# Stacked key terms of a cross-attention: copies with the dim outermost, and queries turned ahead of the wait for the keys

## The edit

The order of the 96 stacked rows changes from term by term (`t r`) to dim by dim (`r t`). Each copy writes partitions `term`, `term + 6`, ... instead of 16 neighbouring ones; its size and its source are as before. `q2_terms` gets its two inner axes exchanged, so that VectorE and ScalarE write it with a stride of six elements. The mask that selects a head is now a matter of the first or second 48 rows and is built by three short GpSimd instructions into `side`. The wait for the key copies moves behind three `stack_queries` and `cross_values(5)`.

```diff
-        q2_terms = sb("q2_terms", [P, NP, TERMS, PAIR], BF16)
+        q2_terms = sb("q2_terms", [P, NP, PAIR, TERMS], BF16)
+        side = sb("side", [P, 2])
...
-                        sp.dma_start(Kx[term * PAIR:(term + 1) * PAIR, :, 0:S],
+                        sp.dma_start(Kx[term:term + (PAIR - 1) * TERMS + 1:TERMS, :, 0:S],
                                      scr_k[part].rearrange("(p r) n -> r p n", r=PAIR)).then_inc(k_stacked, 16)
...
+            nc.gpsimd.memset(side[:], 1.0).then_inc(side_step, 1)
+            pool.wait_ge(side_step, 1)
+            nc.gpsimd.affine_select(out=side[:, 0:1], in_=side[:, 0:1], compare_op=ALU.is_ge, fill=0.0,
+                                    base=QK_ROWS // 2 - 1, pattern=[[0, 1]], channel_multiplier=-1).then_inc(side_step, 1)
+            nc.gpsimd.affine_select(out=side[:, 1:2], in_=side[:, 1:2], compare_op=ALU.is_ge, fill=0.0,
+                                    base=-(QK_ROWS // 2), pattern=[[0, 1]], channel_multiplier=1).then_inc(side_step, 1)
...
-                                   q2_terms[:, p].rearrange("p t r -> p (t r)"), ident_bf[:], start=True, stop=True)
+                                   q2_terms[:, p].rearrange("p r t -> p (r t)"), ident_bf[:], start=True, stop=True)
...
-            pe.wait_ge(k_stacked, 16 * TERMS)
             stack_queries(0)
             stack_queries(1)
             stack_queries(2)
             cross_values(5)
+            pe.wait_ge(k_stacked, 16 * TERMS)
...
-                nc.scalar.activation(q2_terms[:, :, first + 1:first + 1 + others, :],
-                                     q2_terms[:, :, first:first + 1, :].to_broadcast([P, NP, others, PAIR]),
+                nc.scalar.activation(q2_terms[:, :, :, first + 1:first + 1 + others],
+                                     q2_terms[:, :, :, first:first + 1].to_broadcast([P, NP, PAIR, others]),
...
+            act.wait_ge(side_step, 3)
...
-                                         scale=col[0:QK_ROWS, SIDE_MASK + s:SIDE_MASK + s + 1]).then_inc(qx_act, 1)
+                                         scale=side[0:QK_ROWS, s:s + 1]).then_inc(qx_act, 1)
...
-            part = [q2_terms[:, :, Q_PART.index(i), :] for i in range(3)]
+            part = [q2_terms[:, :, :, Q_PART.index(i)] for i in range(3)]
...
+            dve.wait_ge(side_step, 3)
             dve.wait_ge(qx_made, 1)
...
-                                        col[0:QK_ROWS, SIDE_MASK + s:SIDE_MASK + s + 1], None, ALU.mult).then_inc(qx_dve, 1)
+                                        side[0:QK_ROWS, s:s + 1], None, ALU.mult).then_inc(qx_dve, 1)
```

More of the change, by code:

```diff
@@ L290, in build @@
         warm_ready = sem("warm_ready")
-        const_step, fold_step, ident_ready, consts_ready, cols_ready = (
-            sem(n) for n in ("const_step", "fold_step", "ident_ready", "consts_ready", "cols_ready"))
+        const_step, fold_step, side_step, ident_ready, consts_ready, cols_ready = (
+            sem(n) for n in ("const_step", "fold_step", "side_step", "ident_ready", "consts_ready", "cols_ready"))
         ln_stats, ln_mean, ln_var, ln_rstd, ln_done = (
```

## The computation

```python
x = x + _L0_attn_ref(_layernorm(x), ...)                       # causal self-attention with pruning, 16 heads of 8
x = x + _L0_xattn_ref(_layernorm(x), ctx_1024, ctx_1024, ...)  # below
x = x + _L0_ffn_ref(_layernorm(x), ...)                        # 8 routed and 2 shared experts

def _L0_xattn_ref(Q, K, V, Wq, bq, Wk, bk, Wv, bv, Wo, bo):    # Q 4x256x128, K and V 4x1601x128
    q, k, v = proj(Q, Wq, bq), proj(K, Wk, bk), proj(V, Wv, bv)  # 16 heads of dim 8
    scores = jnp.einsum('bhqd,bhkd->bhqk', q, k) / np.sqrt(Dk)
    attn = jax.nn.softmax(scores, axis=-1)
    out = jnp.einsum('bhqk,bhkd->bhqd', attn, v)
    ...
```

## The kernel as it stood

| what | value |
|---|---|
| time, median of 3 runs | 116.86 us (116.25 to 118.96) |
| profiled execution: its own time | 116.13 us |
| profiled execution: span of the slowest core | 114.1 us (cores 112.1 to 114.1) |
| busy: PE, PEld, DVE, ACT, POOL | 93.6, 58.4, 71.8, 59.3, 28.1 us |
| chain that ended last, largest parts | PE 50%, DMA 22% (copies into `Kx` 18%) |
| copies into `Kx`, six of 400.2 KB | 15.5 us from issue to landing, median |
| wait of `stack_queries` (L672) for these copies | 5.4 us |

### One profiled run, no edit

The page is one execution under the profiler, slowest core; times in us unless marked ns, Lnnn a source line. Parts: engine busy times, 40 slices in busy tenths (PEclk is TensorE's granted clock), DMA queues, the critical chain, the costliest instruction groups (busy, mean ns, idle before and its releaser), DMA issues.

```text
span 114.1 us, 2403 instructions; the slowest of 8 cores (112.1 to 114.1 us)
## 1 busy us (share of the span) xinstructions
PE 93.6 (82%) x923; PEld 58.4 (51%) x923; DVE 71.8 (63%) x188; ACT 59.3 (52%) x126; POOL 28.1 (25%) x60
## 2 busy tenths in 40 slices
PE   5999899869999770195888999999899979696861
PEld 2346448546666550262365855656476545464451
DVE  0443889977746572049998889898857701017671
ACT  4015066866784223063554567576755786851570
POOL 2073999960000068031121301011010100001100
PEclk9999999999999998559999999999999999999999
DMA  3989934399999999100000000000000000000000
GB/s 73 206 251 269 282 157 163 125 170 124 122 123 118 115 116 117 19 0 0 0 0 0 6 0 0 9 0 0 6 0 0 6 0 0 0 6 0 3 0 23
DMA packets 2715, 7.43 MB, mean 65 GB/s; under 512 B 400, under 2 KB 912, under 8 KB 2576
## 3 DMA queue, kind: packets, MB, share of 16 engines
q1 hardware_dynamic: 2560, 7.27, 33.8%
q10 hardware_dynamic: 144, 0.01, 0.1%
HBM read 5.99 MB, written 1.30 MB: 64 GB/s over the span
## 4 chain that ended last, share of the span: by engine, by line
PE 50%; DMA 22%; DVE 12%; ACT 9%; issue 4%; DVEq 0%; ACTq 0%
DMA Kx<-scr_k 18%; PE p_y L746 12%; PE p_s L719 10%; PE p_mx L688 7%; DVE set_max L1144 6%; PE p_mx L490 6%; ACT probs L956 5%; DMA scr_k<-k_part 5%; ACT k_part L875 2%; PE p_s L553 2%; PE p_w L759 1%; PE p_w L702 1%; PE p_mx L746 1%; DVE q_head L1024 1%; PE p_w L838 1%
## 5 line engine op out<-in xcount | busy, mean ns | idle before, releaser
L956 ACT ACTIVATE probs<-p_s 128x512 f32<-128x512 f32 (+2 forms) x57 | 30.0, 559 | 16.5 <-PE p_s L719 16.4
L1144 DVE TENSOR_REDUCE set_max<-p_mx 128x1 f32<-128x802 f32 x32 | 30.6, 989 | 5.0 <-PE p_mx L688 4.8
L719 PE MATMUL p_s<-Qx,Kx 128*128 128x256 bf16 (+3 forms) x117 | 19.6, 263 | 3.8 <-ACT probs L956 2.7
L688 PE MATMUL p_mx<-Kx,Qx 128*128 128x401 bf16 x64 | 16.7, 349 | 1.2 <-DVE set_max L1144 1.1
L719 PEld LDWEIGHTS p_s<-Qx,Kx 128*128 128x128 bf16 (+1 forms) x117 | 8.9, 99 | 12.7 <-ACT probs L956 6.6
L746 PE MATMUL p_y<-probs,Vx 128*32 128x128 f32 (+1 forms) x392 | 14.3, 268 | 0.0
L746 PEld LDWEIGHTS p_y<-probs,Vx 128*32 128x32 f32 (+1 forms) x392 | 11.4, 110 | 2.8 <-issue 2.3
L471 POOL CAST xmax_cols<-xmax 128x2 bf16<-128x2 f32 (+1 forms) x9 | 1.7, 192 | 34.0 <-DVE xmax L1153 34.0
L490 PE MATMUL p_mx<-warm 128*128 128x512 bf16 x20 | 8.3, 556 | 1.2 <-DVE warm L1014 1.2
L905 ACT ACTIVATE sprobs<-raw,smin 128x256 f32<-128x256 f32 x16 | 7.2, 502 | 2.8 <-DVE smin L1066 2.7
L875 ACT ACTIVATE k_part<-p_mx,col 128x1024 bf16<-128x1024 f32 (+1 forms) x6 | 5.4, 931 | 4.2 <-PE p_mx L512 4.1
(11 more groups left out here) (215 smaller groups left out, 145.7 us busy)
## 6 DMA issues: line engine op xcount, KB each, us to landing
Kx<-scr_k SPq DMA_DIRECT2D x6, 400.2 KB, 15.5
w<-in_w_all SPq DMA_DIRECT2D x1, 1220.0 KB, 14.0
scr_k<-k_part SPq DMA_DIRECT2D x3, 400.2 KB, 3.7
ctx_sb<-in_ctxT SPq DMA_DIRECT2D x1, 800.5 KB, 7.3
mask<-in_masks SPq DMA_DIRECT2D x1, 576.0 KB, 9.8
rowb<-in_row_bias SPq DMA_DIRECT2D x1, 324.0 KB, 11.6
w<-in_w_all SPq DMA_DIRECT2D x1, 320.0 KB, 4.0
xin<-in_x SPq DMA_DIRECT2D x1, 192.0 KB, 3.7
```

The lines of the kernel that those rows point to most:

```text
L688: mm = pe.matmul(p_mx[:, 2 * (idx % 2) + i, 0:PIECE], Qx[:, p, s, :], Kx[:, p, k0:k0 + PIECE], start=True, stop=True)
L719: mm = pe.matmul(p_sc[n % 2][0:rows, j * width:(j + 1) * width], Kx[:, p, c * P:c * P + rows], Qx[:, p, heads[0]:heads[-1] + 1], start=Tru ...
L956: nc.scalar.activation(probs[0:rows, n % PROBS, 0:width], p_sc[n % 2][0:rows, 0:width], ACT.Exp).then_inc(exp_ready, 1)
L1144: nc.vector.tensor_reduce(set_max[:, p % 2, n // 2, n % 2:n % 2 + 1], p_mx[:, 2 * (idx % 2):2 * (idx % 2) + 2, 0:PIECE], AX.XY, ALU.max).t ...
```

## Measured

The edit cost 3.2% of the run time.

| | before | after |
|---|---|---|
| time, median of 4 runs | 117.91 us (116.25 to 119.89) | 120.11 us (119.18 to 120.75) |
| ratio after / before | | 1.032, 95% interval 1.023 to 1.041: slower |
| profiled execution: its time, its span | 116.13, 114.1 us | 119.18, 117.5 us |

The ratio leaves out executions taken as disturbed: it sets 116.25 and 116.86 us of before against 119.88, 120.35 and 120.49 us of after, while the two medians in the table are only 1.9% apart. What follows is read core by core, because in the profiled execution of after two cores end much later than the others.

What follows compares the result with a forecast made beforehand. The prediction took the copies into `Kx` as the bound, with TensorE idle 5.38 us for them. Earlier query turns (4.0 us) and a clock that stays up (0.6 us) gave 116.9 - 4.0 - 0.6 = 112.3 us, range 111.3 to 114.6.

Steps and rivals of the forecast that it cites:

- Later stages follow the shift: Stages after the query turns and first maxima: they move earlier by the same amount, since their order is untouched.
- the copies: Key copies into `Kx`: writing every sixth partition lands them 10 to 15% sooner, before about 45.4 us, hiding them wholly.
- the moved wait: Wait for the key copies: with their landing unchanged, the first `Kx` matmul moves from 49.43 to about 47.9 us, worth 1.5 us.
- the sum on an undisturbed core: Whole kernel: 4.0 us from earlier query turns plus 0.6 us from the clock, 116.9 - 4.0 - 0.6 = 112.3 us.
- The strided writes of the query terms: Writes of `q2_terms`: together with three GpSimd instructions they cost perhaps 0.1 us.
- The query turns: Query turns on TensorE: they start when the queries are split, near 43.9 instead of 47.94 us, worth 4.0 us.
- the clock: TensorE at projections and first maxima: idle stretch shrinks to about 1.3 us, no fall to 0.50, some 0.6 us gained.
- The strongest way to the other side: Copies into `Kx`: scattered partitions slow each packet, 24 instead of 20.04 us, time 119.3 us; slower by over 2%: 0.03.

## Review

### Why the prediction was wrong

The prediction was 112.3 us, faster by some 4%; measured were 120.11 us against 117.91 us before, and by the ratio of 1.032 the change made the kernel slower.

**The main cause.** The time is that of the slowest of eight cores, and in 20 of the 26 executions with a record of every core this is a core that the change doesn't help. Behind an idle stretch of TensorE of 1.40 us, some 22 us after the start, its clock falls to 0.50 on some cores, for about 6 to 20 us, and the self-attention ends up to about 7 us later. A mean clock of 0.90 or less, which marks the long falls, shows on 28 of 128 recorded cores of the kernel before and on 19 of 80 of the changed one. Such a core takes 118.25 us before and 118.6 us after. Its queries are ready only when even the slow copies have landed (47.8 us): the first query turn started at 50.41 us on such a core of the changed kernel, and at 50.22 us on one of a kernel with the slow copies and only the wait moved. An undisturbed core takes 113.7 and 111.0 us. With six filler matmuls in the idle stretch the changed kernel took 114.03 us and the kernel before 116.5 us: the gain is there once the fall is gone.

So the measured 3.2% can't be called a cost of the change. Run again on one chip, without filler, the two took 120.57 and 120.23 us, with single runs from 114.1 to 123.52 and from 116.04 to 120.72 us. The 3.2% sets two executions of before, 116.25 and 116.86 us, which are at the level of executions without a long fall, against three of after that each had one core with a long fall (118.2 to 118.8 us); the other two times of before, 118.96 and 119.89 us, are left out of it. That these two had the fall is likely and not shown, since their cores are not on record. How many falls a set of runs draws is chance, and so was the sign of the first result. Without a remedy for the fall no difference was found, in either direction.

**The step that failed** is "Later stages follow the shift", by which TensorE's idle 5.38 us became a gain of 4.0 us in the kernel's time. It took the wait for the keys in the one profiled execution as a loss of every core in every execution. It was also a reserve: a fall made a core of the kernel before later by about 4.5 us (113.7 to 118.25) and one of the changed kernel by about 7.6 us (111.0 to 118.6), medians over the cores on record. The change turns the reserve into a gain on cores that don't need it, and the slowest core does. The runs from 116.25 to 118.96 us that were known beforehand were a hint at this spread; the profile showed one execution, one without a fall in the self-attention.

**Right: the copies.** The prediction said that 16 neighbouring partitions hold each packet and that every sixth would be faster. Landing took 9.0 us instead of 15.5 us, at about 210 GB/s instead of 119. The Trainium skill, page "SBUF — State Buffer", section "Door 1: The DMA port swizzle", states that DMA bandwidth depends on how many of the 16 SBUF ports the partitions reach, four neighbouring partitions sharing one. By its formula the 16 neighbours reach 4 ports and the first term's spread rows 13. Its ceiling of 435 GB/s over 16 ports makes an estimate of 109 GB/s for 4 ports; the trace is near it, with 119 GB/s at fully busy engines, and where the two differ the trace decides. By the same figure of that page 13 ports would be an estimate of 353 GB/s, and the trace has about 210: something else limits the spread copies. No run here shows what, or a port itself.

**Right: the moved wait.** 1.5 us was forecast for it with slow copies. With the filler in both, the kernel before took 116.5 us and with the wait moved 115.45 us: 1.05 us, across two chips; the first matmuls on the keys started 1.3 us earlier. Once the copies are fast it gives nothing: the changed kernel with filler took 114.03 us, and 114.08 us with the wait put back.

**Too large: the sum on an undisturbed core.** Forecast were 4.6 us. The median of the undisturbed cores went from 113.7 to 111.0 us, and with filler the time went from 116.5 to 114.03 us. Two terms were off. The strided writes of the query terms were put at 0.1 us and cost 0.92 us on the path (last part ready at 44.60 instead of 43.68 us, both from a start at 42.2 us): the two conversions took 0.60 and 0.81 us instead of 0.44 and 0.30, the last difference 0.58 instead of 0.29, and ScalarE's second copy 0.63 instead of 0.31. The query turns so moved by 3.15 us, not 4.0. And the clock was expected to stay up with an idle stretch of 1.3 us ahead of the turns. That stretch was 2.22 us, also through the late queries. On three of the eight cores of the profile the first four maxima matmuls ran at full clock in 0.85 us, as on core 5:

```profile
45.17 0.85 PE L695 MATMUL p_mx<-Kx,Qx 128*128 128x401 bf16 x4
```

On three others the clock fell and they took 1.55 us, as on the profiled core before the change, whose idle stretch was 5.38 us.

**The strongest way to the other side** was said to be scattered partitions that make each packet slower, at 119.3 us. The time came out near it, by another mechanism: the packets became faster.

### What to carry to other kernels

A wait that the profile of one core shows as pure loss can be the reserve of another core or another execution: before pricing it, look at the spread of the times and at spans and clocks of all cores in several executions, and ask what would end last if the wait were gone. Short idle stretches of TensorE in the middle of a kernel deserve a filler first (here six matmuls brought 3.1% on the kernel before and 5.4% on the changed one); the change that was studied pays only after that (114.03 against 116.5 us). A comparison of two sets of runs is worth little while each draws such falls by chance: count them on both sides first. Spreading a copy's partitions is cheap on the DMA side, but the interchanged axes are paid by the engines that write the other operand with a stride.

### What the runs showed of the hardware

- An idle stretch of 1.40 us, between stretches in which TensorE was all but fully busy, was followed by a fall of the granted clock to 0.50 on some cores and not on others with the same instructions. What decides between them stayed open, but the traces hold a hint: of the 31 cores without filler that had just this 1.40 us, the 6 that fell are among the 12 on which it ended by 23.39 us, and none of the 19 on which it ended later fell. The Trainium skill, page "TensorE: Matmul & The Clock Gate", section "What's actually happening", states that the clock is gated by how busy the engine is; the filler agrees, as none of the 32 cores with it fell at this place, and it shows that even so short a stretch matters.
- The fall lasted long after the engine was fully busy again: in one core it was busy for 4.00 of 4.00 us in each window from 24 to 32 us, at a clock of 0.55 and 0.50, and it was back at full clock only at about 38 us. Being busy doesn't bring the clock back at once.
- Six copies of 16 partitions by 8 rows of 3.2 KB went from 119 to about 210 GB/s by the choice of the partitions alone.
- Writes of 128x128 bf16 values with a stride of six elements took twice as long as in runs of 16, on every core of every trace: 0.58 against 0.29 us for VectorE's last difference, 0.63 against 0.31 us for ScalarE's copy. Both also read with that stride, but reading isn't what costs: VectorE's first difference only reads with it, and took 0.33 us with the stride and 0.38 us without. The conversions from fp32 vary more, with 0.44 to 0.82 us against 0.23 to 0.45 us; why the second of two equal ones mostly took 0.81 us and the first 0.60 us wasn't tried.
